# Spreads of two units by DMA, three query products on GpSimd, values left in PSUM, inputs and end reordered

**Profile.** How to read it: one execution, slowest core, us unless ns; L and a number is a source line. 1 busy time by engine, 2 the same in 40 slices (tenths; PEclk the granted TensorE clock), 3 DMA queues, 4 the chain that set the end, 5 groups by cost and what they waited for, 6 DMA issues and landing times.

```text
span 81.3 us, 2229 instructions
## 1 busy us (share of the span) xinstructions
PE 67.5 (83%) x888; PEld 51.0 (63%) x888; DVE 68.3 (84%) x190; ACT 29.5 (36%) x95; POOL 40.1 (49%) x84
## 2 busy tenths in 40 slices
PE   0299999699975898999968796989999787999960
PEld 0279899368942576686857664577686545677830
DVE  1248869999999989999999699699999999857980
ACT  1858369724481000000030004301983155484320
POOL 7103283018600039999999999699970003300000
PEclk9999999999999999999999999999999999999999
DMA  1888004000000000000000000000000000021144
GB/s 13 283 260 276 9 0 100 6 0 0 8 4 0 0 12 0 0 0 4 8 0 0 0 0 0 0 8 0 0 0 0 0 8 4 0 74 63 64 160 163
DMA packets 3051, 3.11 MB, mean 38 GB/s; under 512 B 352, under 2 KB 2784, under 8 KB 3040
## 3 DMA queue, kind: packets, MB, share of 16 engines
q1 hardware_dynamic: 2464, 2.50, 9.7%
q10 hardware_dynamic: 576, 0.46, 2.0%
HBM read 1.91 MB, written 1.05 MB: 36 GB/s over the span
## 4 chain that ended last, share of the span: by engine, by line
DVE 53%; PE 21%; POOL 7%; issue 6%; DMA 5%; ACT 3%; POOLq 1%; SPq 1%; DVEq 0%
PE ps L774 20%; DVE qk L583 18%; DVE pv L624 12%; DMA cs<-consts_dram 5%; DVE acc L636 4%; DVE pv L636 3%; POOL acc L353 3%; POOL rstd L316 3%; DVE x L643 2%; DVE prob L603 2%; DVE smax L590 2%; DVE ssum L600 2%; POOL pv L353 2%; DVE acc L624 1%; DVE srec L601 1%
## 5 line engine op out<-in xcount | busy, mean ns | idle before, releaser
L774 PE MATMUL ps<-prob,sel 64*128 64x192 f32 (+6 forms) x192 | 17.8, 313 | 2.7 <-DVE pv L624 1.6
L624 DVE TENSOR_TENSOR pv<-ps,v 128x128 f32<-128x128 f32 (+7 forms) x32 | 17.1, 568 | 1.8 <-PE ps L774 0.8
L774 PEld LDWEIGHTS ps<-prob,sel 64*128 64x128 f32 x192 | 13.7, 186 | 6.9 <-DVE pv L624 3.5
L774 PE MATMUL ps<-xn,wp 128*32 128x256 f32 (+1 forms) x208 | 16.7, 385 | 0.2
L353 POOL TENSOR_TENSOR pv<-pv 128x240 f32<-128x240 f32 (+3 forms) x24 | 14.2, 603 | 0.5 <-DVE pv L624 0.5
L774 PE MATMUL ps<-xt 128*128 128x128 f32 x56 | 10.9, 342 | 3.6 <-DMA xt<-x_dram 3.6
L774 PEld LDWEIGHTS ps<-xn,wp 128*32 128x32 f32 (+1 forms) x208 | 11.5, 117 | 2.9 <-ACT xn L424 0.8
L353 POOL TENSOR_TENSOR acc<-acc,pv 128x256 f32<-128x256 f32 (+4 forms) x20 | 12.7, 640 | 0.5
L316 POOL TENSOR_TENSOR rstd<-gvar,mhalf 128x2 f32<-128x2 f32 (+1 forms) x6 | 4.9, 825 | 15.4 <-DVE gvar L530 15.4
L774 PEld LDWEIGHTS ps<-xt 128*128 128x128 f32 x56 | 8.9, 235 | 4.7 <-DMA xt<-x_dram 3.6
L583 DVE TENSOR_TENSOR qk<-q,k 128x672 f32<-128x672 f32 (+7 forms) x21 | 11.2, 598 | 0.0
(11 more groups left out here) (76 smaller groups left out, 91.4 us busy)
## 6 DMA issues: line engine op xcount, KB each, us to landing
out_dram<-x SPq DMA_DIRECT2D x8, 128.0 KB, 1.8
xt<-x_dram SPq DMA_DIRECT2D x2, 256.0 KB, 4.5
wp<-wpack_dram SPq DMA_DIRECT2D x1, 325.0 KB, 5.5
xt<-x_dram ACTq DMA_DIRECT2D x2, 128.0 KB, 3.1
xt<-x_dram SPq DMA_DIRECT2D x2, 128.0 KB, 2.8
sel<-selc_dram SPq DMA_DIRECT2D x4, 64.0 KB, 4.2
cs<-consts_dram ACTq DMA_DIRECT2D x1, 130.0 KB, 3.4
cs<-consts_dram SPq DMA_DIRECT2D x1, 64.0 KB, 4.1
```

The lines of the kernel that those rows point to most:

```text
L624: last = nc.vector.tensor_tensor(o, a, b, ALU.mult)
L774: return nc.tensor.matmul(o, w, m, start=start, stop=stop)
```

**Timings so far.**

| | before |
|---|---|
| time, median of 2 runs | 83.22 us |
| the profiled execution's own time | 83.12 us |
| its span in the trace | 81.3 us |
| TensorE (PE) busy | 67.5 us, 83% |
| VectorE (DVE) busy | 68.3 us, 84% |
| ScalarE (ACT) busy | 29.5 us, 36% |
| GpSimd (POOL) busy | 40.1 us, 49% |
| DMA queues q1, q10 | 2.50 MB and 0.46 MB |
| chain that ended last | DVE 53%, PE 21%, POOL 7%, issue 6%, DMA 5%, ACT 3% |

**Task.**

```python
def dilate_attention(q, k, v, dil):            # 2 heads of 16 channels; 3 x 3 neighbours at distance dil
    attn = softmax(einsum('bhdn,bhdkn->bhnk', q, unfold(k, dil)) * 16 ** -0.5)
    return einsum('bhnk,bhdkn->bnhd', attn, unfold(v, dil))

def L0(x):                                     # four units of 32 channels, dil = 1, 2, 4, 8
    q, k, v = einsum('bchw,oc->bohw', x, w_qkv) split in 3 x 4 units
    gate = softmax(x.mean(axis=(2, 3)) @ w_gate.T + b_gate)
    return concat([dilate_attention(q[i], k[i], v[i], dil[i]) * gate[:, i] for i in range(4)])

def L1(x):                                     # 4 heads of 32 channels; attention of channel on channel
    p = einsum('oc,bchw->bohw', W_qkv, x) + b_qkv
    att = softmax(einsum('bhdn,bhen->bhde', p, p) * 256 ** -0.5)
    return einsum('oc,bchw->bohw', W_proj, att @ p) + b_proj

x = x + L0(group_norm(x, 32 groups))
x = x + L1(group_norm(x, 32 groups))
```

**Change tried.**

- The first half's norms, projections and query products go ahead of the second half's norms; the weights of the query, key and value projections are loaded before the last inputs, everything else later.
- GpSimd makes the query products of unit 3 in the first half and of units 2 and 3 in the second. VectorE keeps the other five, and reads all their queries from PSUM.
- For units 2 and 3 TensorE no longer spreads the probabilities: four DMAs for each unit and half read each row of `prob` 16 times and write the whole tile in SBUF (into `late` for the first half and `qk[s]` for the second). Their values are not copied to SBUF; `multiply_pv` reads them in PSUM.
- Unit 3 of the second half is no longer summed on VectorE except for one column's two additions; TensorE adds its products while it restores (`sum_second`).
- In the second stage the attention weights stay 32 columns wide (`anorm`, no block matrix, four small matmuls), and some copies and one norm change between ScalarE and VectorE. The orders on all engines and the places of `keep_clock` follow.

```diff
+PT_ON_DVE = ((2, 0), (2, 1))
+MT_ON_DVE = ((0, 0), (3, 1))
+NORMS_ON_DVE = ((2, 0), (3, 0), (3, 1))
+PE_UNITS = 2
-        sel = sb("sel", [P, 2, ND, P])
+        sel = sb("sel", [P, 2, PE_UNITS, P])
+        late = sb("late", [P, ND - PE_UNITS, KK * N])
+        DVE_PRODUCTS = list(Q_AT)            # (0,0) (0,1) (0,2) (1,0) (1,1)
+        POOL_PRODUCTS = [(0, 3), (1, 2), (1, 3)]
+        SUM_ORDER = [(0, s) for s in range(ND)] + [(1, 0), (1, 2), (1, 1), (1, 3)]
+        DMA_SPREADS = [(ph, s) for ph in range(PHASES) for s in range(PE_UNITS, ND)]
...
+            sp.dma_start(wp[:, 0:W_1T], wpack[:, 0:W_1T]).then_inc(w_loaded, 16)
             for i in (4, 5):
...
-            sp.dma_start(wp[:], wpack).then_inc(w_loaded, 16)
+            sp.wait_ge(sum_ready, SLOTS + 2)
+            sp.dma_start(cs[:, C_RED:C_END], consts[:, C_RED:C_END]).then_inc(red_loaded, 16)
+            sp.dma_start(wp[:, W_1T:W_END], wpack[:, W_1T:W_END]).then_inc(rest_loaded, 16)
+            sp.dma_start(cs[:, C_ID:C_ID + P], consts[:, C_ID:C_ID + P]).then_inc(id_loaded, 16)
...
+            def spread_by_dma(ph, s):
+
+                t, first = spread_buffer(ph, s)
+                step = t[:].ap[0][0]
+                row = prob[:].ap[0][0]
+                for j in range(4):
+                    u = 32 * j + 2 * SLOTS * s
+                    src = bass.AP(prob, u * row + ph * KK * QP, [[row, P // HD], [0, HD], [1, KK * QP]])
+                    dst = bass.AP(t, first + KK * QP * j, [[step, P], [1, KK * QP]])
+                    sp.dma_start(dst, src).then_inc(spread_loaded[ph, s], 16)
+
+            for ph in range(PHASES):
+                sp.wait_ge(prob_ready, ph + 1)
+                for s in range(PE_UNITS, ND):
+                    spread_by_dma(ph, s)
...
+            def multiply_qk(ph, s):           # GpSimd
+
+                pool.wait_ge(proj_copied, max(copied_by(0, s, ph), copied_by(1, s, ph)))
+                if ph:
+                    pool.wait_ge(scores_ready, summed(0, s))
+                for ci in range(3):
+                    for o, a, b in query_operands(ph, s, ci):
+                        last = nc.gpsimd.tensor_tensor(o, a, b, ALU.mult)
+                last.then_inc(pool_qk_ready, 1)
...
             def multiply_pv(ph, s, chunk):    # VectorE
...
+                elif chunk == 0:
+                    dve.wait_ge(v_ready, DMA_SPREADS.index((ph, s)) + 1)
+                    dve.wait_ge(spread_loaded[ph, s], 16 * 4)
                 if ph and chunk == 0:
                     dve.wait_ge(added, ADDS * (s + 1))
...
+                        a = view(t, first + quarter * (row // QR) + slot * QP + c0, ...)
+                        b = view(ps, V_AT[s] + at * W + c0 + co, [[da * W, m]] + block)
+                        last = nc.vector.tensor_tensor(o, a, b, ALU.mult)
...
+            for i in range(3):                # VectorE, from the first half's softmax on
+                multiply_qk(1, 1, i)
+            for i in range(3):
+                multiply_pv(0, 0, i)
+            softmax_shift(1)
+            for i in range(2):
+                multiply_pv(0, 1, i)
+            softmax_divide(1)
+            multiply_pv(0, 1, 2)
+            for s in range(PE_UNITS, ND):
+                for i in range(3):
+                    multiply_pv(0, s, i)
+            for s in range(PE_UNITS):
+                for i in range(3):
+                    multiply_pv(1, s, i)
...
+                multiply_pv(1, 2, i)
             first_residual(0)
+            multiply_pv(1, 2, 2)
+            first_residual(1)
+            multiply_pv(1, 3, 0)
             second_variance(0)
+            multiply_pv(1, 3, 1)
             second_variance(1)
+            multiply_pv(1, 3, 2)
+            add_neighbours(1, 2)
...
-            add_neighbours(1, 3)
+            add_last_column()
...
+            def sum_second():                 # TensorE, in place of restore(2), restore(3)
...
+                pe.wait_ge(pv_ready, 12 * PHASES)
+                pe.wait_ge(added, ADDS * sum(POOL_SUMS))
+                pe.wait_ge(dve_added, ADDS)
+                for s in range(ND):
+                    tile(s, acc, (ND + s) * N, start=True, stop=s != LAST_UNIT)
+                s = LAST_UNIT
+                for slot in (3, 5, 1, 0, 2, 7):
...
+                    tile(s, pv[s], slot * N, *valid_rows(s, ri), *columns(DIL[s], ci)[:2], stop=slot == 7)
```

More of the change, by code:

```diff
@@ L206, in build @@
         spread_ready = sem("spread_ready")
+        spread_loaded = {unit: sem(f"spread_loaded{unit[0]}{unit[1]}") for unit in DMA_SPREADS}
         pv_ready = sem("pv_ready")
@@ L235, in batch, with copied_by, copy_source, summed @@
             return group(g).start + PHASES * i
[L238 to L241, removed]
+        tiles = [(1, s, 0) for s in range(ND)] + [(0, 3, 0), (1, 0, 1), (1, 2, 1), (0, 2, 1), (1, 3, 1), (0, 3, 1), (1, 1, 1)]
+        tiles += [(2, s, ph) for ph in range(PHASES) for s in range(PE_UNITS)]
+        def copied_by(kind, s, ph):
+            return tiles.index((kind, s, ph)) + 1
+        def copy_source(n):
+            kind, s, ph = tiles[n]
+            if kind == 2 and ph:
+                return 512 * VALUE_BANK + HALF * s
+            return 512 * PROJ_BANKS[n % len(PROJ_BANKS)]
+        def summed(ph, s):
+            return SUM_ORDER.index((ph, s)) + 1
+        def spread_buffer(ph, s):
+            return (qk[s], 0) if ph else (late, (s - PE_UNITS) * KK * N)
+        def query_operands(ph, s, ci):
+            c0, c1, co = columns(DIL[s], ci)
+            in_psum = (ph, s) in Q_AT
+            first = Q_AT[ph, s] if in_psum else (s * PHASES + ph) * N
+            for n, ri, dri, r0, dr, a0, da, rows in pieces(s):
+                o = view(qk[s], (3 * ci + ri) * N + r0 * W + c0, [[dri * N + dr * W, n], [W, rows], [1, c1 - c0]])
+                a = view(ps if in_psum else q, first + r0 * W + c0, [[dr * W, n], [W, rows], [1, c1 - c0]])
+                b = view(k[s], (ph * ROWS[s] + a0) * W + c0 + co, [[da * W, n], [W, rows], [1, c1 - c0]])
+                yield o, a, b
         def x_slice(i):
@@ L444, in copy_fused @@
                 nc.scalar.copy(mT[:, g, i, :], ps[:, BANK[g] + i, 0:P]).then_inc(mT_copied, 1)
-            for n in range(8):
+            for n in range(5):
                 square_sum(n)
             first_norm(4)
-            for n in range(3):
+            for n in range(5, 7):
+                square_sum(n)
+            copy_tile(0)
+            square_sum(7)
+            for n in range(1, 4):
                 copy_tile(n)
@@ L488, in _ @@
             copy_fused(1, 0)
-            for i in range(2):
[L490 to L503, removed]
+            norm(2, 1)
+            copy_fused(1, 1)
+            for g in range(2, 4):
+                for i in range(2):
+                    copy_projection(g, i)
+            copy_pT(3, 0)
+            attention_exp(2)
+            copy_pT(3, 1)
+            attention_exp(3)
+            for i in range(2):
+                copy_fused(2, i)
+            copy_fused(3, 0)
         @block.vector
@@ L570, in multiply_qk @@
                 if ci == 0:
-                    dve.wait_ge(proj_copied, tiles.index((1, s, ph)) + 1)
+                    dve.wait_ge(proj_copied, copied_by(1, s, ph))
+                    dve.wait_ge(q_ready, DVE_PRODUCTS.index((ph, s)) + 1)
                 if ph and ci == 0:
[L573 to L582, removed]
+                    dve.wait_ge(scores_ready, summed(0, s))
+                for o, a, b in query_operands(ph, s, ci):
                     last = nc.vector.tensor_tensor(o, a, b, ALU.mult)
@@ L621, in multiply_pv @@
                         o = view(acc, (ph * ND + s) * N, [[W, rows], [1, nc_]])
-                    a = view(ps, 1024 * (c % 2) + 64 * r0 + W * ri + c0, [[W * dri + 64 * dr, n], [64, rows], [1, nc_]])
-                    b = view(v[s], (ph * ROWS[s] + a0) * W + c0 + co, [[da * W, n], [W, rows], [1, nc_]])
-                    last = nc.vector.tensor_tensor(o, a, b, ALU.mult)
+                    if s < PE_UNITS:
+                        a = view(ps, 1024 * (c % 2) + 64 * r0 + W * ri + c0, [[W * dri + 64 * dr, n], [64, rows], [1, nc_]])
+                        b = view(v[s], (ph * ROWS[s] + a0) * W + c0 + co, [[da * W, n], [W, rows], [1, nc_]])
+                        last = nc.vector.tensor_tensor(o, a, b, ALU.mult)
+                        continue
+                    t, first = spread_buffer(ph, s)
+                    quarter = KK * QP
+                    for i in range(1 if nc_ == W else n):
+                        m = n if nc_ == W else 1
+                        row, slot, at = r0 + dr * i, 3 * ci + ri + dri * i, a0 + da * i
+                        block = [[QR * W, rows // QR], [W, QR], [1, nc_]] if nc_ < W else [[1, rows * W]]
+                        o = view(acc if ci == 1 and n == 1 else pv[s], (ph * ND + s) * N if ci == 1 and n == 1 else
+                                 slot * N + row * W + c0, [[dri * N + dr * W, m]] + block)
```

(201 more changed lines are left out.)

185 lines of the change are left out of this document (90 added, 95 removed).

**Predicted.** VectorE was taken as the limit from 10.8 to 65 us, with GpSimd close beside it; of some 7 us off VectorE, GpSimd's sums let 6 us through: 83.2 - 6 = 77.2 us, range 73.5 to 82.

**Effect.** Change in run time: +48.5%.

The kernel became slower: 124.6 us (median of 11 runs, 122.48 to 126.11) against 83.5 us (median of 10, 82.78 to 84.68). The ratio is 1.4847, with a 95% interval of 1.4758 to 1.4936. The profiled execution took 125.16 us, its span is 123.4 us.

What follows compares the result with a forecast made beforehand.

Steps and rivals of the forecast that it cites:

- The step that failed is the rate: Spread DMAs of units 2 and 3: 1.18 MB per unit and half at 283 GB/s, 4.2 us each, inside other products.
- The way to the other side: Spread DMAs reading only eight partitions: at 100 GB/s four spreads take 47 us, kernel ends near 90 us; slower 0.19.
- VectorE's relief: Query products taken from VectorE, 3.7 us second half and 1.5 first; with shorter last sums and earlier start, some 7 us.
- the earlier start: First half's inputs and weights go ahead of the second's, so the products should start about 1 us sooner.
- unit 3's last sums: VectorE's sums from 62.65 us to the next stage, 1.5 us, of which about 0.4 us stay.
- The second half's sums: GpSimd's 48 sums start about 2.5 us sooner without pauses; ready near 59 us against 64.99, 6 us gained.
- the reordered end: Chain over all engines after the sums; reorder and smaller attention weights pay for VectorE's added copies, counted at nothing.

**Why the prediction was wrong.**

The prediction forecast 77.2 us (73.5 to 82), and the kernel takes 124.6.

**Main cause: the DMAs that spread the probabilities.** The step that failed is the rate. The prediction said that a unit's 1.18 MB would take 4.2 us, at the 283 GB/s of the input loads, and would be hidden behind other products. In the trace of the changed kernel the first 29 us of these DMAs move 52 GB/s, and the products of the first such unit start 25.3 us after its probabilities are ready (51.55 against 26.25); VectorE stands idle for 11.4, 16.0 and 6.9 us ahead of three of the four units, and the last spread ends near 90 us. With the DMAs copying each of the 128 partitions to itself, which leaves the spread of units 2 and 3 out but keeps bytes and packets, the kernel took 86.58 us and, in a second session, 88.88, where the kernel before took 84.07 and 84.79. So some 37 to 39 of the 41 us (124.6 against 83.5) are the DMAs' reading pattern.

**Two things go with the slow rate.** First, the eight rows that a DMA reads sixteen times each lie side by side. In the first ten microseconds a packet of 2304 B held an engine for 340 ns; with the rows two partitions apart for 170, with four for 137, and with each partition copied to itself for at most 98. Second, the DMA share stays near half while the source has eight rows, at any distance, and goes near full where it has 128. With rows four apart alone the kernel took 97.34 us: 28 of the 41 us gone, so the distance is shown as the larger part. Between that and the copy to itself lie another 8.5 to 11 us. The halved engine count and what is left of the longer packets would fit them, but that is argued: the copy to itself changed both at once and also read no row twice, and no run had eight rows on sixteen engines.

The two need not multiply. At the end of the spreads, with the rows side by side, the DMAs moved 55 GB/s at a share of 0.251, with 157 ns a packet; from 27 to 37 us it was 48 GB/s at a share of 0.446. There the rows set the rate, and not the number of engines. The DMA view from 84 to 89 us:

```profile
DMA packets 128, 0.28 MB, mean 55 GB/s; under 512 B 8, under 2 KB 8, under 8 KB 128
...
q1 hardware_dynamic: 128, 0.28, 25.1%
```

On the first, the Trainium skill, page "SBUF — State Buffer", section "Door 1: The DMA port swizzle", says that DMA bandwidth depends on how many of 16 ports the partitions reach, and that four neighbouring partitions share one. By its 435 GB/s over 16 ports, eight neighbours would give an estimated 54 GB/s; the trace agrees with 52 in the first 29 us and 55 at the end, but not with the 93 GB/s from 55 to 90 us as a whole. The same rule puts rows four apart on eight ports, one for each of eight engines, and would leave nothing to wait for; the 137 ns against 98 do not agree, and no run here shows why.

On the second, the page "DMA: Bandwidth & Descriptors" of the Trainium skill, section "Why a DMA increments its semaphore by 16 and not by 1", says that the number of engines is the largest up to 16 that divides the slowest dimension of both access patterns. The trace agrees: a share of 0.45 to 0.53 with eight rows, and of 0.85 with 128.

**The way to the other side was named, but priced too low and given too little weight.** The prediction's one sentence on it said that each DMA reads only eight partitions and put 100 GB/s and 90 us to it, with a chance of 0.19 for slower. The mechanism was the right one; the rate was 52 GB/s at first. The rate of 283 GB/s that carried the forecast came from loads that read device memory and write all 128 partitions: it said nothing of a source of eight rows.

**VectorE's relief was right in its largest term.** The 3.7 + 1.5 us of query products that were to leave it are what its rows lost: 17.5 us before (11.2 + 6.3), 12.3 after. But its whole busy time fell by 4.4 us, where the prediction counted some 7 with the earlier start. Of unit 3's last sums, 0.4 of 1.5 us were to stay; the two additions that did stay take 1.34 us (at 98.05 us). Two of the same size had taken 0.35 us before, when GpSimd had ended its sums (60.66 us); now GpSimd's sums, which end at 100.68 us, run beside them. Unit 2's additions show the same in the kernel before: 0.77 us for one beside GpSimd's sums, 0.29 us after them. The rows of the query products before and after, then the additions and GpSimd's last sum before:

```profile
L583 DVE TENSOR_TENSOR qk<-q,k 128x672 f32<-128x672 f32 (+7 forms) x21 | 11.2, 598 | 0.0
L583 DVE TENSOR_TENSOR qk<-ps,k 128x128 f32<-128x128 f32 (+6 forms) x15 | 6.3, 482 | 0.7 <-ACT k L401 0.7
```

```profile
L649 DVE TENSOR_TENSOR qk<-ps,k 128x720 f32<-128x720 f32 (+6 forms) x18 | 12.3, 742 | 1.1 <-PE ps L867 0.8
```

```profile
58.60 0.77 DVE L636 TENSOR_TENSOR pv<-pv 128x144 f32<-128x144 f32 x1
...
61.24 0.29 DVE L636 TENSOR_TENSOR pv<-pv 128x144 f32<-128x144 f32 x1
...
63.18 0.35 DVE L636 TENSOR_TENSOR pv<-pv 128x64 f32<-128x64 f32 x2
```

```profile
59.99 0.67 POOL L353 TENSOR_TENSOR acc<-acc,pv 128x224 f32<-128x224 f32 x1
```

That the products start 1 us sooner is not shown: they began at 11.49 us in the profile after, and between 9.93 and 10.91 in those of the six runs with other DMAs or orders behind this point, against 10.80 before.

**GpSimd and the end were sized too kindly.** This shows where each partition is copied to itself and the DMAs are quick. The three query products that moved to GpSimd cost it 10.4 us, twice VectorE's time; they were done before the first sum all the same. The second half's sums were expected near 59 us and were there at 62.5. And the reordered end, counted at nothing, cost time: the second stage's norm biases now stand behind the last neighbour sums on VectorE, TensorE is idle for 6.3 us and falls from the upper to the lower clock level, and the residuals of the second half start at 69.06 us, against 64.99 before. With the biases put earlier, the stretch from unit 2's second-half products to these residuals was 3.1 us shorter (17.4 against 20.5) and the median 2.3 us lower (86.54 against 88.88); still no gain over the 84.79 of the kernel before. So with quick DMAs the rest of the change, in the orders that were run, brought nothing either.

**What to carry to other kernels.**

Price a DMA by a row with the same kind of source and destination, above all by how many partitions it reads and how large its first dimension is; the rate of a load that spans all partitions is no price for a copy that repeats eight rows. Where one has to repeat few rows, set them apart in the layout beforehand: here that alone took 124.6 us to 97.3. And when work is taken from an engine, look at what it was ordered around: a short step moved behind a long one can hold back a chain on two other engines.

**What was not expected of the hardware.**

- A DMA issue can hold its engine for long: in the changed kernel SyncE spent 28.9 us on the eight issues of the first half's spreads, and 7.6 us on the same eight with rows four apart (SyncE's timelines, first the changed kernel's).

```profile
26.27 28.93 SPq L345 DMA_DIRECT2D late<-prob  x8
```

```profile
25.36 7.56 SPq L345 DMA_DIRECT2D late<-prob  x8
```

- The spreads grew faster as they went on: 52 GB/s from 26 to 55 us, 93 GB/s from 55 to 90, with nearly the same share of engines (0.45 and 0.43), so that a packet took 160 ns and not 305. That the engines drift apart and so read different rows at one time would fit; it wasn't tried. The DMA view from 55 to 90 us:

```profile
DMA packets 1496, 3.25 MB, mean 93 GB/s; under 512 B 93, under 2 KB 93, under 8 KB 1494
...
q1 hardware_dynamic: 1494, 3.23, 42.8%
```

- VectorE's additions of two tiles in SBUF took 2.7 to 3.8 times as long while GpSimd added beside them: 0.77 against 0.29 us for 128x144, and 1.34 against 0.35 for a pair of 128x64. No run was made to separate this from the rest.
- TensorE's granted clock, at its full level for nearly all of the kernel before, stood at the lower level (0.50) from 56 to 70 and from 90 to 98 us after, where TensorE was busy for less than 0.2 us. Two executions that differ only behind that point had 1.00 and 0.56 between 42 and 48 us, and what followed was 2.3 us later in the second.
